# Constants, first norm, keys, queries, four-bit weight and first self-attention in one block

## The edit

- `set_constants`, the first `normalized`, `first_queries` and layer 0's `self_heads` become one block, `opening`, whose order is given by `opening_plan`. The tokens are the first load on SyncE's queue and `Wq` the first on ScalarE's. The natural weights are loaded and spread to padded rows on VectorE.
- The key projections, the queries, the pieces and the four-bit weight stand as steps between those of the self-attention.
- The softmax's sums come from a ninth column of ones in the values and not from a second product; the result is turned to tokens, divided there on 128x8 reciprocals, and stored in `ys`. `split_cross` adds it to its own result on GpSimd, so `Wp` is applied once.
- The loads for later stages move into `split_cross`; layer 1's first weights are loaded there too, into tiles that are free until later.
- `self_heads`, now for layer 1 alone, loses its causal branches, and its last two score steps become one. In layer 1's cross-attention the wide cast `second` moves from step (3, 5) to (4, 1).

```diff
-def set_constants(nc, k):
...
-def first_queries(nc, k, keys, tiles, xt, wcq, bcq, y, w, at, b, loads):
...
+def opening_plan():
+    plan = [("warm",), ("bank", "xturn", 0), ("bank", "xturn", 1), ("bank", "qproj", 0), ("bank", "kproj", 0),
+            ("bank", "qproj", 1), ("bank", "key", 0), ("step", (("max", 0, 0), ("max", 0, 1))), ("bank", "kproj", 1),
+            ("bank", "key", 1), ("step", (("max", 1, 0),)), ("cut", 0), ("bank", "key", 2), ("bank", "vproj"),
+            ("bank", "key", 3), ("rest", 0), ("bank", "neg", 0),
+            ("step", (("scores", 0, 0), ("max", 1, 1))), ("cut", 1), ("rest", 1), ("bank", "cq"),
+            ("step", (("scores", 0, 1), ("max", 2, 0))), ("bank", "neg", 1), ("pieces",), ("second", 0),
+            ("step", (("scores", 1, 0), ("max", 2, 1))), ("cut", 2), ("third", 0), ("second", 1), ("weigh", 0), ("take", 0),
+            ("bank", "mturn"),
+            ("step", (("scores", 1, 1), ("max", 3, 0))), ("bank", "neg", 2), ("third", 1), ("bank", "turn", 0),
+            ("bank", "mspread"),
+            ("step", (("scores", 2, 0), ("max", 3, 1))), ("cut", 3), ("weigh", 1), ("take", 1), ("bank", "lora"),
+            ("step", (("scores", 2, 1),)), ("bank", "neg", 3), ("bank", "turn", 1),
+            ("step", (("scores", 3, 0), ("scores", 3, 1))), ("weigh", 2), ("take", 2), ("bank", "turn", 2),
+            ("weigh", 3), ("take", 3), ("bank", "turn", 3)]
...
+def opening(nc, k, a, xn, xt, tiles, keys, y2, ys, w, x_dram, loads):
...
+        @block.sync
+        def _(sp):
+            for c in range(NCH):
+                sp.dma_start(k.x[:, c:c + 1, :], x_dram[:, c:c + 1, :]).then_inc(x_in[c], 16)
+            sp.dma_start(wk8[:], a["L0_xattn_Wk"]).then_inc(spaced_in, 16)
+            sp.dma_start(kb[:], a["l0_bk"]).then_inc(proj_in, 16)
+            keys.fetch(sp)
...
+            key_sends, query_sends = tiles.key_sends(), tiles.query_sends()
+            sp.wait_ge(keys.drained, 4)
+            for dst, src in key_sends[0:3]:
+                sp.dma_start(dst, src).then_inc(keys.sent, 16)
+            sp.wait_ge(pads, 2)
+            for i, (dst, src) in enumerate(query_sends):
+                sp.wait_ge(q_cut, (1, 3, 4)[sorted(QPIECE)[i]])
+                sp.dma_start(dst, src).then_inc(q_sent, 16)
+            sp.wait_ge(second, 2)
+            for dst, src in key_sends[3:5]:
+                sp.dma_start(dst, src).then_inc(keys.sent, 16)
+            sp.wait_ge(third, 2)
+            sp.dma_start(*key_sends[5]).then_inc(keys.sent, 16)
...
+                elif kind == "weigh":
...
+                    for t in range(QT):
+                        for j in range(HG):
+                            ins = pe.matmul(obank[SD * j:SD * j + 9, SEEN[t][0]:SEEN[t][1]], v[:, t, HG * n + j, :],
+                                            pr[:, n % 3, j, AT_K[t][0]:AT_K[t][1]], start=(t == 0), stop=(t == QT - 1))
+                    ins.then_inc(pv_done, 1)
...
+                        dve.reciprocal(rden[:], yb[:, :, :, 8]).then_inc(rden_ready, 1)
...
+                elif kind == "rest":
+                    wait_drained(pool, ("key", 3))
+                    c = part(step[1])
+                    pool.tensor_tensor(tiles.kf[:, c], tiles.kf[:, c], tiles.kp[0][:, c], ALU.subtract).then_inc(first, 1)
+                elif kind == "third":
+                    pool.wait_ge(second, step[1] + 1)
+                    c = part(step[1])
+                    pool.tensor_tensor(tiles.kp[2][:, c], tiles.kf[:, c], tiles.kp[1][:, c], ALU.subtract).then_inc(third, 1)
...
@@ split_cross
+            bring(sp, loaded, loads)
...
+                elif step[:2] == ("pair", "turn") and ys is not None:
...
+                    pool.tensor_tensor(y[:, :, cols_of], y[:, :, cols_of], ys[:, :, cols_of], ALU.add).then_inc(joined, 1)
...
@@ wide_plan
-    extra[3, 5] += [("second",)]
+    extra[4, 1] += [("second",)]
```

More of the change, by code:

```diff
@@ L198, in stats @@
                 layer_stats(dve, k, src, c, c, stats_done, aggr_done, var_ready)
-            def norm(c):
+            for c in range(NCH):
                 layer_norm(dve, k, src, xn, c, c, rstd_ready, normed)
[L203 to L208, removed]
         @block.gpsimd
         def _(pool):
-            if keys is not None and src_dram is not None:
-                keys.set_ones(pool)
@@ L214, in _ @@
             for c in range(NCH):
                 layer_rstd(pool, k, c, c, var_ready, rstd_ready)
[L217 to L241, removed]
@@ new lines, in _ @@
+        @block.tensor
+        def _(pe):
+            stay_busy(pe, k, 3, 6)
+            for c in range(NCH):
+                pe.wait_ge(normed, NC * c + NC)
+                for j in range(NC):
+                    ins = pe.transpose(k.ps[:, c, P * j:P * j + P], xn[:, NC * c + j, :], k.ident[:])
+                ins.then_inc(turned, 1)
+            stay_busy(pe, k, 3, 3)
+        @block.scalar
+        def _(act):
+            for c in range(NCH):
+                act.wait_ge(turned, c + 1)
+                for out, g, b in outs:
+                    if g is None:
+                        act.activation(out[:, chunk_cols(c)], k.ps[:, c, 0:CW], ACT.Copy).then_inc(taken, 1)
+                    else:
+                        act.activation(out[:, chunk_cols(c)], k.ps[:, c, 0:CW], ACT.Identity, scale=g, bias=b).then_inc(taken, 1)
@@ L615, in self_plan, with self_heads @@
     return plan, banks, order, acts, by_dve, freed
-def self_heads(nc, k, causal, scale, xq, xk, wq, wk, wv, qb_col, kb_col, vb, w1, b1, x, xo, later=(), loads=()):
+def self_heads(nc, k, scale, xq, xk, wq, wk, wv, w1, b1, x, xo, later, loads):
     plan, banks, order, acts, by_dve, freed = self_plan()
@@ L671, in product @@
                 if of[0] == "scores":
[L672 to L677, removed]
+                    return pe.matmul(bank(of + (i,))[:, at(t)], kf[rows(j), n, P * t:P * t + P], qf[rows(j), n, :],
+                                     start=(t == 0), stop=False)
+                return pe.matmul(bank(of + (i,))[:, at(t)], qf[rows(j), n, P * t:P * t + P], kf[rows(j), n, :],
+                                 start=(t == 0), stop=t == 1)
             def shift(of, i, t):
                 r = slice(SD * (2 * of[2] + i), SD * (2 * of[2] + i) + 2)
[L681 to L688, removed]
+                return pe.matmul(bank(of + (i,))[:, at(t)], ones_b[r, :], nq[r, of[1], :], start=False, stop=t == 1)
             for step in plan:
@@ L730, in _ @@
                                 ins = shift(of, i, t)
[L731 to L747, removed]
+                    ins.then_inc(filled, 2 * len(parts))
                 elif kind == "weigh" and step[2] == "ones":
@@ L1180, in send_pieces @@
         sp.wait_ge(self.sent, 16 * PIECES)
-def first_queries(nc, k, keys, tiles, xt, wcq, bcq, y, w, at, b, loads):
+def opening_plan():
[13 more added lines that the diff above has]
+            ("weigh", 3), ("take", 3), ("bank", "turn", 3)]
+    banks = {}
+    for step in plan:
+        if step[0] == "bank":
+            banks[step[1:]] = len(banks)
+        elif step[0] == "step":
+            for i in range(2):
+                for of in step[1]:
+                    banks[of + (i,)] = len(banks)
+    order = list(banks)
+    drains = []
+    for i, step in enumerate(plan):
+        if step[0] == "step":
+            if plan[i + 1][:2] == ("bank", "neg"):
+                drains.append(plan[i + 1])
+            drains.append(step)
+        elif step not in drains:
+            drains.append(step)
+    drained = []
+    for step in drains:
+        drained += [step[1:]] if step[0] == "bank" else []
+        drained += [of + (i,) for i in range(2) for of in step[1]] if step[0] == "step" else []
+    by_dve = {of: of[0] in ("kproj", "max", "turn", "mturn", "mspread", "lora") for of in order}
+    freed = {of: 1 + sum(1 for o in drained[:i] if by_dve[o] == by_dve[of]) for i, of in enumerate(drained)}
+    return plan, banks, order, drains, by_dve, freed
@@ new lines, in _ @@
+            sp.wait_ge(pads, 1)
+            for dst, src in tiles.free_sends():
+                sp.dma_start(dst, src).then_inc(free_sent, 16)
+            sp.dma_start(w, a["L0_ffn_kernel"]).then_inc(int_in, 16)
+            sp.dma_start(at[:], a["l0_lora_at"]).then_inc(int_in, 16)
+            sp.dma_start(lb[:], a["L0_ffn_b"]).then_inc(int_in, 16)
+            sp.dma_start(bo[:], spread(a["L0_xattn_bp"])).then_inc(bias_in, 16)
+            sp.dma_start(bv[:], spread(a["L0_xattn_bv"])).then_inc(bias_in, 16)
@@ new lines, in _ @@
+            for dst, src in loads:
+                sp.dma_start(dst, src).then_inc(loaded, 16)
+            key_sends, query_sends = tiles.key_sends(), tiles.query_sends()
[6 more added lines that the diff above has]
+                sp.dma_start(dst, src).then_inc(q_sent, 16)
@@ L1202, in _ @@
+            sp.wait_ge(second, 2)
[3 more added lines that the diff above has]
+            sp.dma_start(*key_sends[5]).then_inc(keys.sent, 16)
```

(194 more changed lines are left out.)

393 lines of the change are left out of this document (211 added, 182 removed).

## The computation

```python
def L0(x, ctx):                       # 16 heads of 8
    xn = layernorm(x)
    q, k, v = heads(xn @ Wq + bq), heads(xn @ Wk + bk), heads(xn @ Wv + bv)
    y = softmax(where(tril, q @ k.T * scale, -inf)) @ v            # self-attention, causal
    qc, kc, vc = heads(xn @ Wcq + bcq), heads(ctx @ Wck + bck), heads(ctx @ Wcv + bcv)
    y = y + softmax(qc @ kc.T * scale) @ vc                        # cross-attention over 1601 tokens
    x = x + (merge(y) @ Wp + bp)
    w = clip(round(W / s), -8, 7) * s,  s = max|W| / 7             # the four-bit weight
    return x + (layernorm(x) @ (w + a @ b) + bias)
```

## Baseline

| | us |
|---|---|
| runs | 620.4, 622.26, 665.84 |
| median | 622.26 |
| the profiled execution's own time | 620.54 |
| its span, slowest core (core 4) | 618.8 |
| spans of the eight cores | 608.5 to 618.8 |
| busy in the span: PE, DVE, ACT, POOL | 505.0, 324.8, 294.7, 92.8 |
| mean granted TensorE clock, die 0 and die 1 | 0.902, 0.903 |

### One profiled run, no edit

How to read it: one execution, slowest core, us unless ns; L and a number is a source line. 1 busy time by engine, 2 the same in 40 slices (tenths; PEclk the granted TensorE clock), 3 DMA queues, 4 the chain that set the end, 5 groups by cost and what they waited for, 6 DMA issues and landing times. The chain is left out here.

```text
span 618.8 us, 11763 instructions; the slowest of 8 cores (608.5 to 618.8 us)
## 1 busy us (share of the span) xinstructions
PE 505.0 (82%) x4741; PEld 254.5 (41%) x4741; DVE 324.8 (52%) x600; ACT 294.7 (48%) x622; POOL 92.8 (15%) x199
## 2 busy tenths in 40 slices
PE   4289789998777778899997989997878867999854
PEld 2156533332344553345443545554636432333222
DVE  2434678885235663444443335522354457888345
ACT  3125248889314434644444244444213426888821
POOL 2411000000144442020002020001121220000011
PEclk9999759999779989998999599998799886999955
DMA  5484000000054011002003200000010010000000
GB/s 119 33 166 75 2 0 1 2 2 2 1 124 155 1 28 32 1 8 77 1 2 80 54 6 24 2 1 1 1 35 1 0 27 1 1 3 1 1 1 10
DMA packets 21717, 16.72 MB, mean 27 GB/s; under 512 B 7822, under 2 KB 18222, under 8 KB 21662
## 3 DMA queue, kind: packets, MB, share of 16 engines
q1 hardware_dynamic: 21566, 15.76, 12.1%
q0 software_dynamic: 96, 0.20, 0.1%
HBM read 9.30 MB, written 0.13 MB: 15 GB/s over the span
## 5 line engine op out<-in xcount | busy, mean ns | idle before, releaser
L1496 DVE TENSOR_REDUCE mx<-ps 128x2 f32<-128x1024 f32 x96 | 113.9, 1222 | 19.9 <-PE ps L1377 17.5
L1481 ACT ACTIVATE probs<-ps 128x512 f32<-128x512 f32 (+1 forms) x224 | 114.8, 567 | 19.2 <-PE ps L1420 15.6
L1836 DVE TENSOR_REDUCE mx<-ps 128x2 f32<-128x802 f32 x64 | 62.4, 991 | 90.5 <-PE ps L1675 90.5
L1820 ACT ACTIVATE probs<-ps 128x512 f32<-128x512 f32 (+1 forms) x112 | 57.3, 563 | 67.6 <-PE ps L1750 67.6
L1439 PE MATMUL ps<-probs,v 128*9 128x256 f32 (+1 forms) x832 | 70.9, 391 | 3.8 <-ACT oc L1488 2.6
L1729 PE MATMUL ps<-qf,kf 32*128 32x256 f32 (+1 forms) x416 | 62.1, 414 | 9.1 <-ACT probs L1820 6.2
L1675 PE MATMUL ps<-kf,qf 32*128 32x401 f32 x256 | 59.4, 560 | 0.0
L1729 PEld LDWEIGHTS ps<-qf,kf 32*128 32x128 f32 (+1 forms) x416 | 35.9, 188 | 38.3 <-ACT probs L1820 24.2
L1420 PE MATMUL ps<-qs,kt 64*128 64x256 bf16 (+1 forms) x416 | 44.1, 285 | 9.0 <-ACT probs L1481 7.8
L1377 PE MATMUL ps<-kt,qs 64*128 64x512 bf16 x192 | 41.8, 433 | 7.2 <-DVE mx L1496 4.2
L1766 PE MATMUL ps<-probs,v 128*32 128x256 f32 (+1 forms) x416 | 36.9, 402 | 3.8 <-ACT probs L1820 3.8
(11 more groups left out here) (388 smaller groups left out, 772.6 us busy)
## 6 DMA issues: line engine op xcount, KB each, us to landing
kt<-k SPq DMA_DIRECT2D x12, 400.2 KB, 6.9
li<-in_L_xattn_a_li_w SPq DMA_DIRECT2D x5, 256.0 KB, 4.0
kt<-ones_rows SPq DMA_DIRECT2D x2, 400.2 KB, 5.0
qs<-q_pieces SPq DMA_DIRECT2D x9, 64.0 KB, 9.8
wq<-in_l_wq SPq DMA_DIRECT2D x2, 256.0 KB, 4.4
wk<-in_l_wk SPq DMA_DIRECT2D x2, 256.0 KB, 4.7
wv<-in_l_wv SPq DMA_DIRECT2D x2, 256.0 KB, 4.9
w<-in_l_w_t SPq DMA_DIRECT2D x2, 256.0 KB, 6.7
```

The source lines that it names most:

```text
L1481: act.activation(pr[0:m, s % RINGS, i, 0:wide], bank(of)[0:m, 0:wide], ACT.Exp, scale=scale).then_inc(bank_free, 1)
L1496: dve.tensor_reduce(mx[:, h, 4 * (T // 3) + T % 3, :], two(of), AX_X, ALU.max).then_inc(pair_free, 1)
L1820: act.activation(pr[0:m, s % RINGS, i, 0:wide], bank(of)[0:m, 0:wide], ACT.Exp, scale=scale).then_inc(bank_free, 1)
L1836: dve.tensor_reduce(mx[:, p % 2, i, :], two(of)[:, :, 0:CH], AX_X, ALU.max).then_inc(pair_free, 1)
```

## Timing with the edit

The edit saved 6.3% of the run time.

| | before | after |
|---|---|---|
| runs, us | 620.4, 622.26, 631.06, 665.84 | 579.87, 581.98, 584.48, 601.22 |
| median of all these runs, us | 626.66 | 583.23 |
| profiled execution, us | 620.54 | 601.22 |
| spans of the cores, us | 608.5 to 618.8 | 573.4 to 583.0, and one of 599.4 |
| start of layer 0's cross-attention, mean of cores, us | 68.0 | 42.1 |

The kernel is faster: ratio 0.9369, 95% interval 0.9275 to 0.9463, some 39 us of 621. In some executions one core, or a few, hold a lower granted clock for longer than the others (in the profile after it is core 1, at 0.50 from 209.1 to 256.9 us); such runs and cores are left out of every comparison here, so of the profile after core 4 (573.4 us) is read, and the stage means leave out the disturbed core. A stage is the time from the first to the last instruction of its function's lines, averaged over the cores.

What follows compares the result with a forecast made beforehand. The stretch ahead of the cross-attention was taken as bound by order and meetings of blocks, not one engine. 22 us off 622, with the rest about even, gave 600 us, 8 times in 10 between 591 and 610.

Steps and rivals of the forecast that it cites:

- the size forecast for the opening: Stretch ahead of layer 0's cross-attention: one block starts the self-attention's first projection earlier, so 22 us go.
- layer 1 gains or loses under 1 us: Layer 1, with the moved loads lying under a long cross-attention: its time changes by under 1 us.
- I take that as even: First projection to cross-attention, 38.9 us: added key projections, queries, turns and weight balance the removed reciprocals, second product and output projection.
- the 2 us for the queries, the turns and the weight: Work added between first projection and cross-attention, beside 4.3 us of key projections: about 2 us.
- The start: Self-attention's first projection: with the tokens first in the queue it starts at 9 to 11 us, against 32.59.
- The rival price: Opening: GpSimd's subtractions beside VectorE's maxima slow the cuts; gain only 11 us, time 611 us; within 2%, chance 0.11.

## Review

### Why the prediction was wrong

The forecast was 600 us, 591 to 610; the median of the four runs of the kernel after is 583 us.

**The main cause of the gain: the opening.** Taking four blocks into one starts the self-attention's first projection at 7.7 us in the mean of the cores, not at 29.0, and layer 0's cross-attention at 42.1, not at 68.0 us. This part was forecast as 22 us. With the wide cast of layer 1 put back to its old place and the rest of the change kept, the kernel took 597 to 602 us against 622.34 (ratio 0.9617, 0.9536 to 0.9698), some 24 us less, so the size forecast for the opening was about right. Of the 25.9 us at the start of the cross-attention, 24.1 are left when layer 1's cross-attention begins (208.9 against 233.1 us): layer 0's cross-attention took 1.0 us longer, and layer 1's self-attention 1.5 us (41.4 against 39.9).

**The step that failed: "layer 1 gains or loses under 1 us".** The one-line move of the wide cast from step (3, 5) to (4, 1) got no price of its own. Layer 1's cross-attention fell from 190.7 to 179.8 us, by 10.9 us. In the kernel before, ScalarE reached the cast while GpSimd still worked on its input, waited 3.42 us, and held up the exponentials that stood behind it in the same queue; TensorE stood still for 3.81 us and then ran at the granted clock of 0.50 (1.2 GHz) for 13.6 to 27.3 us by core. Moved alone in the kernel before, the cast gave a ratio of 0.9766 (0.9701 to 0.983), 14.3 us by the medians, and that stage took 179.2 us; put back in the kernel after, it made the stage 191.3 us again; and at its old place, but with its input made one step earlier, the stage took 180.1 us. So the wait, and not the place of the cast or the time of the stage, is the cause. How the 11 us divide between the stand and the half clock behind it isn't shown, as no run took one away alone. The time is that of the slowest core, and the stage took 188.1 to 194.8 us by core before and 178.2 to 181.4 after, which would account for a gain in the kernel's time above the mean's 11 us; that wasn't tried by itself. The forecast named no row of layer 1: the idle time of 3.42 us ahead of the cast, with its releaser beside it, and the clock of 0.50 behind it would have shown the cost.

That half clock follows a stand of TensorE is also what the Trainium skill says, in "TensorE: Matmul & The Clock Gate", Part 1: The HAM clock gate: the lower rate is what an idle engine falls back to, and activity lifts it. On the fall the trace agrees, with 0.50 behind the stand of 3.81 us, and 1.00 for over 40 us behind that place in the run where the stand was taken out. On the rise the trace shows how late it can come: on core 4 the clock was back 13.7 us after its fall, with TensorE busy for 4.35 to 5.00 of every 5 us.

**"I take that as even."** The forecast set the added keys, queries and turns against the wide reciprocals, the second product and the output projection that went out. From the first projection to the cross-attention it took 39.0 us before and 34.5 us after, 4.5 us less. On core 4, where it is 4.2 us less, 3.6 us of them lie in the tail: the 8.3 us from the last exponential to the cross-attention (63.2 to 71.5 us) became 4.7 (37.3 to 42.0). A part of the rest may be the clock, as the first 4.3 us of this stretch before lay ahead of the first recorded rise. Of the terms, the 2 us for the queries, the turns and the weight, and what the second product and the output projection take, stand in none of the rows named for them; in the trace before, the queries and the weight's small products alone keep TensorE busy for 2.9 us. Where the added work stands matters: put ahead of the self-attention instead of between its steps, it made the cross-attention start 9.8 us later.

**The start.** The first projection was put at 9 to 11 us and came at 7.1 to 8.3. The 32.6 us that it was set against are those of the slowest core, where loads for later stages ended the block; the cores' mean was 29.0. The start came some 2 us earlier than forecast, and the time that it was set against lay 3.6 us too late; these two nearly cancel, and so it is in part luck that the mean's 21.3 us lie so near the 22 of the forecast. Those loads, moved out alone, gave 2.4 us at the cross-attention and a ratio of 0.9895 (0.9833 to 0.9956). With the context loaded ahead of the tokens the cross-attention started 5.3 us later, so the tokens' place in the queue is worth that much, with the clock of 0.57 that the first projections then had.

**The rival price did not come.** It said that GpSimd's subtractions would hold VectorE at the maxima. The maxima read the products' banks: beside a subtraction of GpSimd's, one of 128x256 took 0.41 us, as without it. The first subtraction of the query pieces took 3.48 us beside one of GpSimd's before, and 0.42 us after, where GpSimd's had just ended. The Trainium skill, in "SBUF — State Buffer", SBUF: two separate sides, says that these two engines share a pair of ports which one instruction holds to its end. The 3.48 us agree with that, and so do the 1.6 to 1.8 us of the same operations when the keys were put first.

What stays open: how the 21.3 us of the earlier first projection divide between the meetings of blocks taken out, the shorter chain ahead of it and the earlier rise of the clock (5.6 us after, 36.9 us before, on core 4); no run took the meetings out alone, or left out the idle products that now keep TensorE busy from 2.23 us. The softmax's sums from a ninth column in place of a second product were not tried by themselves.

### What to carry to other kernels

Price every moved step of a diff, the one-line ones too: read the row of that operation for its idle time and its releaser, and if it waits for another engine, ask who stands behind it in its queue. A wait of 3.4 us in one queue cost 11 us in this stage, as TensorE stood still and ran at half clock afterwards. Work on a chain over several engines was cheaper here between the steps of a longer stage than ahead of it. Take a saving from the mean of the cores when a row differs from core to core.

### What the runs showed of the hardware

- The half clock lasts long after a short stand: behind the same 3.81 us it held for 13.6 to 27.3 us by core in the kernel before, and 13.6 to 23.9 us in the kernel after with the cast put back. On one core of each, TensorE was busy for 4.2 to 5.0 of every 5 us of it.
- Around the end of the opening the clock stood at half for 13.7 to 20.5 us by core before and for 20.5 us after (39.7 to 60.2 us on core 4; 71.1 to 91.6 before), so a shorter tail did not save that.
- VectorE's 128x256 cast of one operand, too, took 1.56 us beside GpSimd's subtraction and 0.28 us without it; its maxima did not grow.
